# Graph attention and expert layer on 8 cores: scores straight as columns, the first value units reordered, fewer compares on VectorE

## The edit

It does three things. The scores are computed directly as columns: for each token tile the transposed x is the stationary side and the score weights (64 and 32 columns) the moving one, the row form with its copies and turning matmuls is gone, and VectorE adds the high and the low part. The order of the first units moves: the x transposes come before the weight transposes, s1 is turned after all scores, unit n+1 is made before the den work, and the copies of the high parts of den on ScalarE come after unit 2. And among the first 40 mask units ScalarE takes 3, 3, 3, 2 blocks (before 3, 2), ScalarE's value copies come 2 units later, and VectorE's own block is compared and multiplied by the adjacency in one operation, while its AND covers the other three blocks.

```diff
+UNITS_MADE = 40
-ON_ACT = (3, 2)
+ON_ACT = (3, 3, 3, 2)
+ON_ACT_LAST = (3, 2)
-LEAD = 4
+LEAD = 6
+POOL_LEAD = 4
...
-        CMP = [BJ - ON_ACT[n % len(ON_ACT)] for n in range(SLOTS)]
+        CMP = [BJ - (ON_ACT[n % 4] if n < UNITS_MADE else ON_ACT_LAST[n % 2]) for n in range(SLOTS)]
+        OWN = [n for n in range(SLOTS) if CMP[n] > 1]
...
+            def column_half(i):
+                a, b = NT // 2 * i, NT // 2 * (i + 1)
+                dve.wait_ge(cols_ready, i + 1)
+                cols = scores_of(a, b)
+                step(nc.vector.tensor_tensor(s2[:, a:b, :], cols[:, :, 0:H], by_token(slice(a, b), H), ALU.mult))
+                SU_TAKEN[0] = step(nc.vector.tensor_tensor(s2c[:, a:b, :], cols[:, :, 2 * H:3 * H], by_token(slice(a, b), H), ALU.mult))
+                settle()
+                step(nc.vector.tensor_tensor(s2[:, a:b, :], s2[:, a:b, :], s2c[:, a:b, :], ALU.add))
...
             def masks(n):
                 h, b = n // NB, n % NB
+                others = BJ
+                if CMP[n] > 1:
+                    others = BJ - 1
+                    if n >= RING:
+                        dve.wait_ge(batch_done, n - RING + 1)
+                    dve.wait_ge(s1_in[h % S1_RING], 16 * (h // S1_RING + 1))
+                    nc.vector.scalar_tensor_tensor(mask[:, n % RING, others, :].bitcast(U8), s1_bc[:, h % S1_RING, :],
+                                                   s2_neg[:, BJ * b + others, h:h + 1], adj[:, BJ * b + others, :].bitcast(U8),
+                                                   ALU.is_gt, ALU.mult).then_inc(cmp_ready, 1)
                 dve.wait_ge(relu_ready, n + 1)
-                for k in range(BJ - CMP[n] + 1, BJ):
-                    nc.vector.tensor_scalar(mask[:, n % RING, k, :].bitcast(U8), s1_bc[:, h % S1_RING, :],
-                                            s2_neg[:, BJ * b + k, h:h + 1], float(ONE8),
-                                            ALU.is_gt, ALU.mult).then_inc(cmp_ready, 1)
-                if CMP[n] > 1:
-                    dve.wait_ge(cmp_ready, sum(CMP[:n + 1]) - (n + 1))
                 dve.wait_ge(cmp_pool, n + 1)
-                m = V32(mask[:, n % RING])
-                nc.vector.tensor_tensor(m, m, V32(adj[:, BJ * b:BJ * (b + 1), :]), ALU.bitwise_and).then_inc(mask_ready, 1)
+                m = V32(mask[:, n % RING, 0:others])
+                nc.vector.tensor_tensor(m, m, V32(adj[:, BJ * b:BJ * b + others, :]), ALU.bitwise_and).then_inc(mask_ready, 1)
...
             uv_make(0)
-            for n in range(UPH):
+            uv_rest(0)
+            row_exponents()
+            for n in range(1, UPH):
+                uv_make(n)
+                if n == 1:
+                    den_rests()
+                elif n == 2:
+                    den_lows()
+                elif n == 3:
+                    fix_adj()
                 uv_rest(n)
-                if n == 0:
-                    den_rests()
-                elif n == 1:
-                    den_lows()
-                if n == 1:
-                    fix_adj()
-                if n + 1 < UPH:
-                    uv_make(n + 1)
...
-            for s in range(2):
-                nc.scalar.copy(den_at(s, 0), den_hi[:, s]).then_inc(den_uv_ok, 1)
             for n in range(UPH):
+                if n == 1:
+                    act.wait_ge(su_dve, SU_COLS[0])
+                    nc.scalar.activation(row_a[:], y_lo[:], ACT.Exp, scale=0.8).then_inc(exp_ok, 1)
+                    nc.scalar.activation(row_c[:], y_hi[:], ACT.Exp, scale=-0.8).then_inc(exp_ok, 1)
                 uv_hi(n)
                 uv_mid(n)
-                if n == 0:
+                if n == 1:
+                    act.wait_ge(den_hi_ok, 2)
                     for s in range(2):
                         act.wait_ge(den_rest_ok, s + 1)
                         nc.scalar.copy(den_at(s, 1), upper(den[:, s])).then_inc(den_mid_ok, 1)
+                if n == 2:
+                    act.wait_ge(den_hi_ok, 2)
+                    for s in range(2):
+                        nc.scalar.copy(den_at(s, 0), den_hi[:, s]).then_inc(den_uv_ok, 1)
...
-            def score_rows(c):
+            def scores(a, b):
                 pe.wait_ge(su_dve, SU_W12[0])
-                pe.wait_ge(xl_ok, QT * (c + 1))
-                if c >= 2:
-                    pe.wait_ge(rows_kept, c - 1)
-                cs = slice(c * CQ, (c + 1) * CQ)
-                rows = bank[4 + c % 2]
-                if c < 2:
-                    pe.wait_ge(ws_lo_ok, KT)
-                for k in range(KT):
-                    mm(rows[0:4 * H, :], w12[:, k], xT_hi[:, k, cs], start=(k == 0), stop=False, skip_group_check=True)
-                    last = mm(rows[0:2 * H, :], w12[:, k, 0], xT_lo[:, k, cs], start=False, stop=(k == KT - 1),
-                              skip_group_check=True)
-                last.then_inc(rows_ready, 1)
+                for t in range(a, b):
+                    pe.wait_ge(xl_ok, max(t, NT // 4 * 3 + t // (NT // 2)) + 1)
+                    o = slice(t * P, (t + 1) * P)
+                    both = scores_of(t, t + 1)[:, 0]
+                    for k in range(KT):
+                        mm(both, xT_hi[:, k, o], w12[:, k], start=(k == 0), stop=False, skip_group_check=True)
+                        last = mm(both[:, 0:2 * H], xT_lo[:, k, o], w12[:, k, 0], start=False, stop=(k == KT - 1),
+                                  skip_group_check=True)
+                last.then_inc(cols_ready, 1)
...
             score_columns()
+            turn_x(12, 16)
             turn_weights()
-            turn_x(12, 16)
-            score_rows(0)
-            own_columns()
-            score_rows(1)
+            scores(0, NT // 2)
+            scores(NT // 2, NT)
+            pe.wait_ge(ws_lo_ok, 2)
             own_rows_back()
-            for q in range(NQ):
-                if q >= 2:
-                    score_rows(q)
-                if q >= 1:
-                    all_columns(q - 1)
-            all_columns(NQ - 1).then_inc(cols_ready, 1)
+            pe.wait_ge(ws_lo_ok, KT)
             project_tile(0, 0)
```

More of the change, by code:

```diff
@@ L114, in build @@
         row_c = keep("row_c", [P, RT, H], F32)
+        s1_own = keep("s1_own", [P, RT, H], F32)
+        y_hi = keep("y_hi", [P, RT, H], F32)
+        y_lo = keep("y_lo", [P, RT, H], F32)
         S = ExitStack()
@@ L142, in build @@
         w12 = keep("w12", [P, KT, 2, 2 * H], F32R, S)
-        s21T = keep("s21T", [2 * 2 * H, N], F32, S)
-        twice = keep("twice", [2 * 2 * H, 2 * H], F32, S)
         s2 = keep("s2", [P, NT, H], F32, S)
-        s1_own = keep("s1_own", [P, RT, H], F32, S)
+        s1_own_lo = keep("s1_own_lo", [P, RT, H], F32, S)
         most_here = keep("most_here", [P, H], F32, S)
@@ L151, in build @@
         s2c = keep("s2c", [P, NT, H], F32, S)
-        y_hi = keep("y_hi", [P, RT, H], F32, S)
-        y_lo = keep("y_lo", [P, RT, H], F32, S)
         bst0 = keep("bst0", [P, NT, 6], F32, S)
@@ L263, in build @@
         ws_lo_ok = sem("ws_lo_ok")
-        own_cols = sem("own_cols")
         own_turned = sem("own_turned")
@@ L267, in build @@
         most_turned = sem("most_turned")
-        rows_ready = sem("rows_ready")
-        rows_kept = sem("rows_kept")
         cols_ready = sem("cols_ready")
@@ L439, in rows_bank, with scores_of @@
             return bank[4 if n == 1 else 5]
+        def scores_of(a, b):
+            n = NT // 2
+            return bank[a // n][:].rearrange("p (t s) -> p t s", t=n)[:, a % n:a % n + b - a]
         def back_bank(t):
@@ L449, in build @@
         SU, SU_VAR = [0], [0] * 3
-        SU_W12, SU_TWICE, SU_OWN, SU_MOST, SU_DIAG, SU_S2C, SU_COLS = [0], [0], [0], [0], [0], [0], [0]
+        SU_W12, SU_OWN, SU_TAKEN, SU_MOST, SU_DIAG, SU_S2C, SU_COLS = [0], [0], [0], [0], [0], [0], [0]
         block = ctx.enter_context(nc.Block())
@@ L503, in score_weights, with weight_lows @@
                 SU_W12[0] = step(nc.vector.tensor_tensor(w12[:, :, 1, :], raw, w12[:, :, 0, :].bitcast(F32), ALU.subtract))
-            def weight_lows():
-                for k in range(KT):
+            def weight_lows(a, b):
+                for k in range(a, b):
                     dve.wait_ge(ws_hi_ok, k + 1)
@@ L516, in own_scores @@
             def own_scores():
-                dve.wait_ge(own_cols, 1)
-                cols = bank[7][:, 0:RT * 2 * H].rearrange("p (t s) -> p t s", t=RT)
-                SU_OWN[0] = step(nc.vector.tensor_tensor(s1_own[:], cols[:, :, H:2 * H], by_token(slice(0, RT), H), ALU.mult))
+                dve.wait_ge(cols_ready, 1)
+                cols = scores_of(0, RT)
+                step(nc.vector.tensor_tensor(s1_own[:], cols[:, :, H:2 * H], by_token(slice(0, RT), H), ALU.mult))
+                step(nc.vector.tensor_tensor(s1_own_lo[:], cols[:, :, 3 * H:4 * H], by_token(slice(0, RT), H), ALU.mult))
+                settle()
+                SU_OWN[0] = step(nc.vector.tensor_tensor(s1_own[:], s1_own[:], s1_own_lo[:], ALU.add))
```

(75 more changed lines are left out.)

## The program it belongs to

```python
def gnn(x, adj, W_seq, a1, a2, W_out, b_out):      # x (2048, 512), 16 heads of 32
    seq = (x @ W_seq).reshape(N, H, DH)
    score1 = jnp.einsum('nhd,d->hn', seq, a1)
    score2 = jnp.einsum('nhd,d->hn', seq, a2)
    scores = jax.nn.leaky_relu(score1[:, :, None] + score2[:, None, :], negative_slope=0.2)
    scores = scores + (1.0 - adj)[None, :, :] * MASK_VAL
    attn = jax.nn.softmax(scores, axis=-1)
    hidden = jnp.einsum('hij,jhd->ihd', attn, seq).reshape(N, D_IN)
    return jax.nn.elu(hidden @ W_out + b_out)

x = x + gnn(layernorm(x), adj, ...)
x = x + ffn(layernorm(x))     # 8 experts of 1024 hidden, top 2 of them, silu(h1) * h2, W3
```

## Where the time went without the edit

| | before |
|---|---|
| measured, median of 3 | 379.42 us (379.0 to 379.82) |
| profiled execution | 379.34 us, slowest core's span 377.6 us |
| TensorE busy | 346.6 us (92%) |
| VectorE busy | 317.5 us (84%) |
| ScalarE busy | 257.9 us (68%) |
| GpSimd busy | 128.8 us (34%) |
| chain that ended last | TensorE 37%, VectorE 25%, DMA 13%, GpSimd 12%, issue 8% |

### One profiled run, no edit

The page is one execution under the profiler, slowest core; times in us unless marked ns, Lnnn a source line. Parts: engine busy times, 40 slices in busy tenths (PEclk is TensorE's granted clock), DMA queues, the critical chain, the costliest instruction groups (busy, mean ns, idle before and its releaser), DMA issues.

```text
span 377.6 us, 6181 instructions; the slowest of 8 cores (370.3 to 377.6 us)
## 1 busy us (share of the span) xinstructions
PE 346.6 (92%) x2190; PEld 285.7 (76%) x2190; DVE 317.5 (84%) x553; ACT 257.9 (68%) x477; POOL 128.8 (34%) x115
## 2 busy tenths in 40 slices
PE   7999999959899779999768899999999999999993
PEld 7997799958889558885434678778888888888782
DVE  2787389998999999889958798889899998989752
ACT  1725276867888689998058367867887878878740
POOL 1341122799956769999210920000000000000000
PEclk9988999989999989999969999999999999999999
DMA  6966400002003015850462479997999999999801
GB/s 159 300 122 36 43 3 0 2 0 16 16 15 26 6 17 110 249 156 0 124 211 84 167 227 321 316 305 240 288 325 316 319 319 309 321 303 324 281 1 62
DMA packets 18134, 60.79 MB, mean 161 GB/s; under 512 B 4257, under 2 KB 6321, under 8 KB 18098
## 3 DMA queue, kind: packets, MB, share of 16 engines
q1 hardware_dynamic: 15986, 59.81, 53.0%
q0 software_dynamic: 2112, 0.52, 2.6%
HBM read 61.36 MB, written 0.54 MB: 164 GB/s over the span
## 4 chain that ended last, share of the span: by engine, by line
PE 37%; DVE 25%; DMA 13%; POOL 12%; issue 8%; ACT 3%; SPq 1%; DVEq 0%; ACTq 0%; POOLq 0%
DMA w_raw<-ffn_w 10%; POOL mask L1053 9%; PE bank L1310 8%; PE bank L1312 7%; PE bank L1311 7%; DVE uvf L572 4%; DMA xall<-x 3%; DVE uvr L595 3%; DVE up_lo L670 3%; DVE mask L617 2%; POOL uv L1060 2%; DVE mask L610 2%; DVE oh L778 2%; ACT up_hi L1132 2%; PE bank L1586 1%
## 5 line engine op out<-in xcount | busy, mean ns | idle before, releaser
L1053 POOL TENSOR_SCALAR mask<-s_bc,s_neg 128x256 uint8<-128x256 f32 x64 | 83.0, 1312 | 14.8 <-PE bank L1368 14.7
L670 DVE TENSOR_TENSOR up_lo<-w_raw,up_hi 128x1024 fp32r<-128x1024 f32 x62 | 77.1, 1244 | 13.1 <-ACT up_hi L1132 12.7
L1132 ACT CAST up_hi<-w_raw 128x1024 fp32r<-128x1024 f32 x64 | 67.6, 1056 | 24.4 <-DMA w_raw<-ffn_w 23.9
L1116 ACT ACTIVATE mask<-s_bc,s_big 128x256 fp8e5<-128x256 f32 x160 | 66.7, 496 | 0.7 <-DMA s_bc<-s_rows 0.6
L1368 PE MATMUL bank<-uv,mask 128*128 128x198 bf16 x512 | 55.7, 255 | 10.6 <-DVE mask L617 5.7
L1368 PEld LDWEIGHTS bank<-uv,mask 128*128 128x128 fp8e5 x512 | 46.0, 100 | 22.6 <-issue 6.7
L1310 PE MATMUL bank<-up_hi,Xe_hi 128*128 128x512 f32 x128 | 51.4, 401 | 2.0 <-DVE Xe_lo L785 1.8
L1312 PE MATMUL bank<-up_hi,Xe_lo 128*128 128x512 f32 x128 | 50.3, 393 | 0.0
L1311 PE MATMUL bank<-up_lo,Xe_hi 128*128 128x512 f32 x128 | 50.3, 393 | 0.0
L1133 ACT CAST dn_hi<-w_raw 128x512 fp32r<-128x512 f32 x64 | 39.9, 624 | 0.0
L673 DVE TENSOR_TENSOR dn_lo<-w_raw,dn_hi 128x512 fp32r<-128x512 f32 x56 | 38.2, 683 | 0.0
(11 more groups left out here) (203 smaller groups left out, 701.6 us busy)
## 6 DMA issues: line engine op xcount, KB each, us to landing
w_raw<-ffn_w SPq DMA_DIRECT2D x64, 768.0 KB, 6.7
xall<-x SPq DMA_DIRECT2D x4, 512.0 KB, 8.2
xall<-x SPq DMA_DIRECT2D x2, 1024.0 KB, 15.7
s_bc<-s_rows SPq DMA_DIRECT2D x16, 128.0 KB, 4.5
w_seqT<-W_seqT SPq DMA_DIRECT2D x1, 1024.0 KB, 11.9
w_out<-W_out SPq DMA_DIRECT2D x1, 1024.0 KB
adj<-adjT POOLq DMA_DIRECT2D x4, 128.0 KB, 7.4
acc<-x SPq DMA_DIRECT2D x1, 512.0 KB
```

Source lines behind the costliest of these rows:

```text
L670: nc.vector.tensor_tensor(ul, raw_at(u)[:, 0:WUP], uh.bitcast(F32), ALU.subtract).then_inc(up_lo_ok, 1)
L1053: nc.gpsimd.tensor_scalar(mask[:, n % RING, k, :].bitcast(U8), s1_bc[:, h % S1_RING, :], s2_neg[:, BJ * b + k, h:h + 1], float(ONE8), ALU. ...
L1116: last = nc.scalar.activation(mask[:, n % RING, k, :], s1_bc[:, h % S1_RING, :], ACT.Relu, scale=BIG, bias=s2_big[:, BJ * b + k, h:h + 1], ...
L1132: nc.scalar.copy(uh, raw_at(u)[:, 0:WUP]).then_inc(up_hi_ok, 1)
```

## Timing with the edit

Run time went up by 2.2%.

The kernel after takes 387.82 us (387.11 to 389.9, 4 runs), the one before beside it 379.4 us: a ratio of 1.0216, 95% interval [1.0193, 1.0238], 8.4 us slower.

The account below looks back on a forecast made before the run. Bounds: VectorE then GpSimd, released by the scores, to the first mask unit; then VectorE, later GpSimd. Start 0 or +7 us, masks -4: -4 at full clock, +3 at half, weighed -1 to -3, giving 377.0 us (372.5 to 384.0).

Parts of the forecast that it names:

- That the clock might fall: Score matmuls: TensorE's clock falls to half during the narrow matmuls, as it did during the 8-column ones; chance 45%.
- the strongest way to the other side: Scores to first units: the clock stays low through the narrow score matmuls, first units start 7 us late, 383 us.
- What it would cost if it fell: Scores at half clock: about 18 us, ending near 51 us, 5 later; the first mask unit some 7 us later.
- Its rate of 0.14 us for a matmul: 8-column matmuls after the clock fell: 7 in a microsecond, 0.14 us each, taken as nearest case for the scores.
- At full clock 0.09 us each: Score matmuls at full clock: 0.09 us each, scores end at 44.5 us, 1.7 earlier.
- A stall of 1.5 us on the den copies: Before the first mask unit: den copies wait behind ScalarE's second middle part, a new stall of about 1.5 us.
- VectorE's work in this stretch unchanged: Reordered units before the first mask unit: VectorE's work stays as it was.
- The mask part: First 40 mask units: compares 4.9 and AND 1.2 leave VectorE, 6 us; TensorE's idle time lets perhaps 4 through.
- the later half: Second half of the mask units, bound by GpSimd's one block per unit: nothing changes.
- The sum: Whole kernel: 0 - 4 = -4 us at full clock, 7 - 4 = +3 at half clock; weighed, about -1 to -3.

## Afterwards

### Why the prediction was wrong

The prediction was 377.0 us in a range of 372.5 to 384.0, with faster more likely than not. Measured were 387.8 us against 379.4 before.

**The main cause.** The new score matmuls have only 64 or 32 moving columns. With nothing else between them TensorE's clock fell to 1.2 GHz soon after they began and stayed there until past their end: 0.43 us a pair in place of 0.225. The stretch from the first score matmul to the first value unit, in which every other engine waits, grew from 18.2 us to 29.7 us (median of the cores; 32.3 on the slowest). With the same matmuls 256 columns wide the clock stayed at 2.4 GHz, the stretch took 20.4 us and the kernel 376.8 us; with 32 matmuls of 512 columns added among the narrow ones the clock stayed there too and the stretch took 26.5 us; with the scores as rows again the kernel took 374.5 us. The kernel before took 377.8 to 377.9 us beside these three. The Trainium skill, in "TensorE: Matmul & The Clock Gate" (Part 1, "What's actually happening"), says that a gate halves TensorE's clock according to how busy the engine has lately been. The two levels agree with these traces. But full busy time in the profile did not keep the clock up: on the slowest core TensorE was busy 20.00 of the 20 us from 36 to 56 us, at half the clock.

**That the clock might fall, with a chance of 45%.** The mechanism was named, from the fall during the 8-column matmuls in the trace before, which four of its eight cores show, and it was the strongest way to the other side. The forecast put full clock first; with the score matmuls the clock fell on all eight cores.

**What it would cost if it fell, 5 us in the scores and 7 in all (383 us).** This is the step that failed: the term for half clock was too small by more than half. Its rate of 0.14 us for a matmul came from counting the 7 instructions that a window of one microsecond of 8-column matmuls holds. Such a count includes the instructions that reach in over its edges, and each lasts longer than it is apart from the next. The chain of the kernel before has the same 8-column matmuls at their true distance, first at full clock, then at half:

```profile
22.89 1.34 PE bank L1567 x12
25.04 1.29 PE bank L1567 x6
```

That is 0.112 us and 0.215 us each. The score matmuls took the same: at half clock 0.43 us a pair, 0.213 each, or 27.3 us for 128. On the slowest core, where 13 pairs still ran at full clock, the scores took 24.5 us in place of 13.3, from the start of the first matmul to the start of the last (before, the last of the small ones that make columns). The low clock outlasted them and slowed the first projections and the small matmuls of the maximum: from there to the first value unit 7.8 us passed, before 4.9, and 4.9 also with the extra matmuls that kept the clock at 2.4 GHz. So the first value unit came 11.5 us later on the median core (14.1 on the slowest), where the forecast had the scores 5 us and the first mask unit 7 us later.

**At full clock 0.09 us each, and the scores 1.7 us sooner.** The same counting error. The full-clock distance is 0.1125 us, so 14.4 us against 13.3: even at full clock the new form does not save anything, and the whole stretch would be 19.3 us against 18.2 for rows, an estimate from the run with extra matmuls (26.5 us less 7.2). The kernel with wide matmuls, at 0.12 us a matmul and with VectorE's additions in four steps, took 20.4. The row form has 32 matmuls of 512 columns and 36 small turning ones in the profile, the column form 128, each with its own 128-column load.

**A stall of 1.5 us on the den copies.** It came, a little smaller: VectorE stands idle for 1.2 us on all eight cores until ScalarE's middle part of den (the exponentials whose sums divide the result) is there. The slowest core:

```profile
75.23 2.46 DVE L606 TENSOR_TENSOR uv<-den 128x256 bf16<-128x256 f32 x2 [1.16 <-ACT uv L1274]
```

But the forecast also left VectorE's work in this stretch unchanged, and its busy time fell from 31.79 to 30.41 us (third of the busy times; before, then after):

```profile
50.93:83.00 32.07, 28.23 (x238) 27.82 (x236) 31.79 (x31) 24.36 (x30) 19.04 (x10) 1.00 0.00 1
65.10:96.91 31.81, 29.08 (x240) 28.66 (x238) 30.41 (x35) 26.68 (x38) 18.43 (x10) 0.98 0.01 1
```

So from the first value unit to the first AND it took 31.8 us, 0.3 us less than before.

**The mask part, 4 us: 6 us off VectorE, of which 4 pass through.** That VectorE sets the pace there was right: from the first AND to the last value unit made the time fell from 51.4 to 48.4 us, 3 us, and on the slowest core VectorE's busy time fell from 49.4 to 46.3 us, about as much. That the forecast of 4 came near is in part luck, since both factors were off. Little of the saving was lost on the way, but it was 3 us and not 6 in this part: it holds only 26 of the first 40 units, whose compares fell from 13 to 6. Over the whole run VectorE saved 4.3 us (48.7 to 44.4): the ANDs gave 1.3 us, about the 1.2 foreseen, but the compares only 3.0 in place of 4.9, as a fused operation, which stands in 22 units, takes 0.581 us on average where a compare took 0.495. As foretold, the later half, in which GpSimd sets the pace, kept its 44.6 us.

**The sum.** Taken at +3 us at half clock and -4 at full clock, it would have been about +8 and -1 with the measured terms (11.5 us more for the scores as they are and 2.2 us with wide matmuls, 3.3 us back from there to the last value unit): the kernel after and the one with wide matmuls stand near these, at 8.4 us slower and at a ratio of 0.9979, about 1 us faster.

### What to carry to other kernels

Where a chain of TensorE work has few moving columns to a weight load, look at the granted clock in that stretch as well as at the instruction count: full busy time did not keep it up here. If the form is needed, widen the moving side with repeated columns, or put other work with many columns between; 256 columns cost 0.12 us here where 64 or 32 cost 0.1125. And take the pace of a pipelined engine from the starts in the chain, never from the number of instructions in a short window.

### What the hardware showed unexpectedly

- Adding 32 matmuls of 512 columns (7.2 us of work at full clock) among 128 narrow ones shortened the stretch by 3.2 us, 29.7 to 26.5, since the clock then stayed at 2.4 GHz.
- A matmul of 256 moving columns with a 128-column load took 0.12 us, one of 64 or 32 columns on average 0.1125 us, and before, one of 8 columns with the same load 0.112 us. So between 8 and 64 columns the width does not set the pace; the load is the likely one, which no run separates. At half clock they took 0.213 us, nearly twice.
- One operation for compare and AND cost 0.581 us on average, the compare alone 0.495 us; the shortest ones took 0.469 and 0.340 us. A quarter less of the AND saved 0.056 us only.
